# Issuing the dispatch's indexed transfers in groups of four, each held for the shared experts' progress

## What was changed

Ahead of the first transfer of each group of four, except the very first, GpSimd waits until `hid_used` has reached seven eighths of the number of the transfer, that is three and a half steps a group rounded down, and at most `starts[routed_at[0]] - 2 * TURN`, which is 168 - 8 = 160 steps. There are 47 such waits.

```diff
                     for n in range(N):
                         top = ROWS[n % TILES]
+                        if n % 4 == 0 and n + N * k:
+                            pool.wait_ge(hid_used, min((n + N * k) * 7 // 8, starts[routed_at[0]] - 2 * TURN))
                         pool.indirect_dma_start(out=slots, out_offset=bass.IndirectOffsetOnAxis(
                             ap=places[0:top, k, n:n + 1], axis=0), in_=rows[0:top, n, :], in_offset=None
                             ).then_inc(scattered, 16)
```

## The program it belongs to

```python
def _L1_ffn_ref(x, gate_w, gate_b, sw1, sb1, sw2, sb2, rw1, rb1, rw2, rb2):
    B, S, D, F, E, NS, K = (2, 512, 128, 512, 8, 2, 2)
    t = x.reshape(-1, d)
    hs = jax.nn.gelu(jnp.einsum('td,nfd->ntf', t, sw1) + sb1[:, None, :], approximate=False)
    shared = jnp.einsum('ntf,ndf->td', hs, sw2) + sb2.sum(axis=0)
    probs = jax.nn.softmax(t @ gate_w.T + gate_b, axis=-1)
    top_v, top_i = jax.lax.top_k(probs, K)
    cw = jnp.zeros_like(probs).at[jnp.arange(T)[:, None], top_i].add(top_v)
    hr = jax.nn.gelu(jnp.einsum('td,efd->etf', t, rw1) + rb1[:, None, :], approximate=False)
    oe = jnp.einsum('etf,efd->etd', hr, rw2) + rb2[:, None, :]
    routed = jnp.einsum('etd,te->td', oe, cw)
    return (shared + routed).reshape(b, s, d)
h = h + _L1_ffn_ref(_layernorm(h, axis=-1), ...)
```

## The kernel as it stood

| | |
|---|---|
| time, median of 3 runs | 3233.26 us (3231.79 to 3234.27) |
| profiled execution, its own time | 3231.56 us |
| span of its records | 3229.8 us |
| TensorE busy in the span | 2803.3 us (87%) |
| VectorE, ScalarE, GpSimd busy | 2396.7, 1872.7, 1008.8 us |
| mean granted TensorE clock | 0.934 of full speed |

### One profiled run, no edit

One profiled execution on the slowest core, in us unless ns is written; L12 is line 12 of the kernel. 1 busy time (PEld: TensorE's weight loads), 2 busy tenths in 40 slices (PEclk: granted clock), 3 DMA queues, 4 the chain that ended last, 5 costly groups with the idle time before them and its releaser, 6 DMA issues. The chain is left out here.

```text
span 3229.8 us, 56269 instructions
## 1 busy us (share of the span) xinstructions
PE 2803.3 (87%) x16922; PEld 2238.2 (69%) x16922; DVE 2396.7 (74%) x4399; ACT 1872.7 (58%) x3098; POOL 1008.8 (31%) x873
## 2 busy tenths in 40 slices
PE   8975999999999999419999999588854799799994
PEld 8975666665666665318999999588844688688883
DVE  4544888888888886787999999367737666577776
ACT  3343466666666666308888888244422577577773
POOL 0033000000000000204555555233302577466664
PEclk9988899999999999759999999699977899899997
DMA  1138454354344341002332222230040211277767
GB/s 51 33 139 276 63 67 59 50 65 61 48 64 62 51 61 23 27 7 82 89 86 85 85 90 86 71 122 0 0 157 14 89 47 48 86 241 239 251 194 228
DMA packets 149262, 290.48 MB, mean 90 GB/s; under 512 B 23006, under 2 KB 77981, under 8 KB 142220
## 3 DMA queue, kind: packets, MB, share of 16 engines
q1 hardware_dynamic: 135564, 264.13, 33.5%
q0 software_dynamic: 13568, 24.75, 2.3%
HBM read 203.15 MB, written 87.11 MB: 90 GB/s over the span
## 5 line engine op out<-in xcount | busy, mean ns | idle before, releaser
L840 DVE TENSOR_REDUCE part_max<-to_dve 128x1 f32<-128x374 f32 (+1 forms) x1536 | 744.1, 540 | 163.3 <-PE to_dve L750 148.7
L902 ACT ACTIVATE probs<-score 128x748 f32<-128x748 f32 x768 | 579.7, 794 | 404.0 <-PE score L770 402.5
L750 PE MATMUL to_dve<-k_stack,q_stack 127*128 127x374 f32 (+1 forms) x1536 | 509.3, 377 | 31.4 <-DMA k_stack<-k_parts 31.3
L750 PEld LDWEIGHTS to_dve<-k_stack,q_stack 127*128 127x128 f32 (+1 forms) x1536 | 272.3, 189 | 300.1 <-DVE part_max L840 252.5
L2458 DVE TENSOR_TENSOR m_hid_lo<-m_hid,m_hid_hi 128x512 fp32r<-128x512 f32 x408 | 288.9, 709 | 162.3 <-ACT m_hid_hi L2431 161.6
L770 PE MATMUL score<-q_stack,k_stack 128*128 128x374 f32 x1536 | 394.7, 339 | 0.0
L1357 DVE TENSOR_TENSOR f_hid_lo_c<-f_hid_c,f_hid_hi_c 128x748 fp32r<-128x748 f32 x256 | 350.0, 1376 | 42.6 <-ACT f_hid_hi_c L1340 40.4
L680 POOL TENSOR_TENSOR h<-h,o_rows 128x256 f32 (+2 forms) x96 | 49.3, 530 | 945.1 <-DVE o_rows L863 945.1
L1253 POOL TENSOR_TENSOR f_acc_c<-f_acc_c,f_gate_c 128x748 f32<-128x748 f32 x112 | 253.0, 2258 | 259.6 <-DVE f_gate_c L1373 259.3
L786 PE MATMUL o_sum<-probs,v_sb 128*17 128x374 f32 (+1 forms) x3072 | 315.8, 483 | 16.4 <-ACT o_cols L893 14.0
L1335 ACT ACTIVATE f_hid_c<-f_up_c,c_b 128x374 f32<-128x374 f32 x512 | 268.6, 571 | 76.2 <-DVE f_hid_lo_c L1357 51.9
(11 more groups left out here) (412 smaller groups left out, 6168.1 us busy)
## 6 DMA issues: line engine op xcount, KB each, us to landing
m_weights<-e_records SPq DMA_DIRECT2D x54, 1028.0 KB, 7.0
f_gate_c<-c_gates SPq DMA_DIRECT2D x128, 374.0 KB, 3.4
q_stack<-q_parts SPq DMA_DIRECT2D x128, 187.0 KB, 5.5
k_stack<-k_parts SPq DMA_DIRECT2D x128, 187.0 KB, 9.4
e_slots<-blank SPq DMA_DIRECT2D x54, 260.0 KB, 3.7
m_row_in<-e_slots SPq DMA_DIRECT2D x54, 260.0 KB, 3.1
m_weights<-e_sums SPq DMA_DIRECT2D x16, 640.0 KB
e_records<-rec_parts SPq DMA_DIRECT2D x16, 512.0 KB, 3.7
```

Source lines behind the costliest of these rows:

```text
L750: last = pe.matmul(ring[bank][0:ROWS[c], 0:HALF], q_stack[its_slot][0:MAX_ROW, head, c * P:c * P + ROWS[c]], k_stack[its_slot][0:MAX_ROW, ...
L840: dve.tensor_reduce(part_max[0:ROWS[c], head, c, half:half + 1], ring[bank][0:ROWS[c], 0:HALF], AX.X, ALU.max).then_inc(used, 1)
L902: act.activation(probs[:, s % 2, head, :, :], score[e % 2][:, :, 0:HALF], ACT.Exp).then_inc(prob_done, 1)
```

## On the chip

The kernel needs nearly the same time, 0.13% more.

| | before | after |
|---|---|---|
| time, median of 24 runs | 3232.52 us (3229.29 to 3236.09) | 3236.35 us (3233.4 to 3240.51) |
| ratio | | 1.0013, 95% interval 1.0007 to 1.0019 |
| profiled execution, span | 3229.8 us | 3234.0 us |
| first to last start of the 192 transfers | 261.80 us | 265.57 us |
| busy time of the 192 transfers | 199.4 us | 195.1 us |

The kernel became 3.8 us slower, which is within 0.2%. Single runs scatter by some 7 us, and other stages have a part in it: in the profiled execution after the change the dispatch begins 1.78 us later, before the change has any effect. Behind TensorE's pause the rest of the kernel took 1.3 us less than before (439.9 against 441.2 us). So the pause of TensorE, taken inside one execution, leaves these stages out, and it grew by 3.72 us.

What follows compares the result with a forecast made beforehand. The prediction took GpSimd's dispatch to bound the kernel where the change acts. It summed 3233.3 us, 6.3 us of delay at the start and 1 us for satisfied waits to 3240.5 us, range 3234 to 3245 us.

Steps and rivals of the forecast that it cites:

- The path and the place of the hold: GpSimd's 192 transfers release TensorE; the delay arises at the start, as group two waits for step seven, at 2538.3 us.
- the class it held likeliest: Whole kernel: slower by over 0.2%, chance 0.54, against 0.41 for within 0.2% and 0.05 for faster by over 0.2%.
- a later last transfer is paid in full: End of the dispatch: each microsecond by which the last transfer starts later is paid in full, TensorE having stood still 16.53 us.
- gates hold only at the start: Dispatch: gates open every 5.28 us, four transfers take 5.48 us, so only the start is held, by 6.2 to 6.5 us.
- What 47 waits cost: Between transfers on GpSimd: some hundredths of a microsecond per satisfied wait, 0 to 2.8 us in all, 1 in the sum.
- the delay would hardly be made up: Rest of the dispatch: later gates open ahead of the shifted transfers, so the 6.2 to 6.5 us of delay hardly shrink.
- shrinking transfers: Gated groups: stretched transfers (1.19 against 0.96 us) shrink, gates set the pace, about 3228.5 us; faster by over 0.2% given 0.05.

## Looking back

### Why the prediction was right, and which term was off

**The main cause.** The dispatch is the path to the end of the stage, and the change holds it back at its start for a TensorE that begins late. Transfer 4 (counted from 0) used to start about 5 us after the first one; now it waits for three steps of the shared experts, 6.0 us beyond the usual gap of 0.30 us. With that one gate alone, and 46 waits removed, the kernel took 3236.26 us (ratio 1.0016, 1.0007 to 1.0025), as much as the changed kernel's 3236.35 us (1.0013, 1.0007 to 1.0019). With all thresholds a chunk (eight steps) higher the first gate held 12.4 us longer and TensorE's pause before the routed rows was 12.8 us longer.

The forecast was 3240.5 us, in a range of 3234 to 3245 us, and 3236.35 us were measured. The path and the place of the hold were right; the size was not, and the class it held likeliest, slower by over 0.2%, didn't come.

**That a later last transfer is paid in full** held: the last transfer came 3.8 us later relative to the first, TensorE's pause grew from 16.53 to 20.25 us, and the median by 3.8 us.

**That gates hold only at the start** held. The forecast read 6.2 to 6.5 us of delay at transfer 8 from the end of step seven; measured were 6.0 us at transfer 4 and 0.5 us more at transfer 8. It missed four small holds at transfers 16 to 40, 1.44 us together, since it set the gates' pace (5.28 us a group) against a mean of 5.48 us for four transfers that contains stretched ones and the gap of 3.2 us ahead of transfer 111, while the first gated groups ran at about 5.1 us.

**What 47 waits cost** was put at 0 to 2.8 us, with 1 in the sum. The gaps it was estimated from (0.28 us behind a wait, 0.30 us without one) gave no such cost. With 45 waits that are met before their group comes, the kernel took 1.0003 of the time before (0.9994 to 1.0012), and the gaps between transfers summed to 63.4 us against 63.3 us. The cost is nil: the wait disappears in the 0.30 us that lie between transfers anyway.

**That the delay would hardly be made up** was the step that failed. Of 7.95 us held, 4.2 us didn't reach TensorE's pause; the transfers took 195.1 us instead of 199.4 us. Measured against VectorE's work (the last `m_made`, the addition of the bias, in this stage), the changed kernel's transfers were 5.5 us later than before at transfer 95, 4.1 us at transfer 124 and 3.8 us at the last. The forecast had named shrinking transfers as its rival, but as something that gating in groups would do, and it read them from a 1.19 us of the very first transfer, which stays at 1.19 us even where no other is stretched; the sum held none of it. The run with one gate shows that grouping isn't needed for it: there the transfers took 197.3 us, and TensorE's pause was 20.15 us, as with all 47.

The mechanism lies in VectorE. A transfer that starts with 0.2 to 0.3 us left of the running subtraction `m_hid_lo` takes 1.09 us on average, with 0.3 to 0.4 us left 1.22 us, and with less than 0.2 us left or none running 0.97 us. With that subtraction cut to 8 of 512 columns in this stage (the rest of the low part left zero), no gates, 81 of 82 stretched transfers were gone, TensorE's pause fell from 16.53 to 2.66 us, and the one execution took 3218.34 us against a median of 3232.76 us. The page "SBUF — State Buffer" of the Trainium skill, section "SBUF: two separate sides", says that VectorE and GpSimd share a pair of ports that whichever starts first holds for its whole instruction, and counts VectorE operations with two SBUF inputs among those that take it, though only against a GpSimd operation that reads SBUF. `m_hid_lo` has two such inputs; whether an indexed transfer counts as such a reader no run here shows. The trace agrees in so far as a transfer loses time to what is left of a subtraction already running (but not to less than 0.2 us). It doesn't show the reverse: the subtraction took 0.68 to 0.69 us also where it began inside a transfer.

This also sets how much is made up. A stretched transfer and its gap take 1.10 + 0.30 = 1.40 us, which is the spacing of four of the eight subtractions in a chunk, so the transfers are drawn along behind them: in the free run nine fall on each chunk of 12.08 us, with the start of `m_made` (VectorE's addition of the bias to the chunk's product, once a chunk) 0.41 to 0.45 us into a transfer in chunk after chunk. Transfers that are behind it catch up: in the changed kernel `m_made` started 0.02, 0.16, 0.29, 0.39 and 0.42 us into a transfer from the second chunk to the sixth. So many transfers had started when the given `m_made` began:

| `m_made` | 1 | 2 | 5 | 10 | 14 | 20 (last of the stage) | pause, us |
|---|---|---|---|---|---|---|---|
| before | 14 | 23 | 50 | 95 | 127 | 181 | 16.53 |
| 45 waits, all met early | 15 | 24 | 51 | 96 | 128 | 182 | 15.16 |
| changed kernel | 9 | 19 | 46 | 91 | 124 | 178 | 20.25 |
| the gate at transfer 4 alone | 10 | 19 | 46 | 91 | 124 | 178 | 20.15 |
| all thresholds a chunk higher | 4 | 9 | 37 | 82 | 114 | 168 | 33.09 |

The changed kernel and the one with a single gate held for 7.95 and 6.6 us in their traces, were both four transfers late by the second `m_made` and three at the end, and cost the same. The fourth place is regained between transfers 96 and 124, where two long gaps (2.4 us for the landings of the first choice, 3.2 to 3.5 us of unknown cause) break the rhythm; with all thresholds a chunk higher it is not regained. At the end each transfer more or less counts one unstretched transfer and its gap, 0.96 + 0.30 = 1.26 us: one early gave 1.4 us of pause, three late 3.7 and 3.6 us, thirteen late 16.6 us. That the rhythm comes from the subtraction is borne out by the kernel with 8 columns, where it is gone. That it returns after any hold, and which way the two long gaps turn out, is read from one trace of each kernel, and the pause already differs by one transfer between the two kernels without a hold. The split of the 3.8 us into three transfers is therefore less certain than the slowdown itself.

In the sum, 7.3 us more than before were forecast and 3.8 us measured. The difference of 3.5 us is accounted for within 0.2 us: the transfers got shorter by 4.3 us and the waits didn't cost their 1 us, while the holds (7.95 us) were 1.65 us longer than the 6.3 us of the sum, and 4.3 + 1 - 1.65 = 3.65 us.

### What to carry to other kernels

Where a stream of equal transfers is itself the path, a gate that ties it to another engine holds it back and gave nothing here in return, and it costs most at the start, if that engine starts later than the stream: compare the gate's time and the free start for the first groups, one by one. Before pricing a shift of such a stream, lay it beside VectorE's timeline: if its members are stretched by a regular VectorE operation, a hold is not paid one for one, and the stretch may be the larger prize (here 13.9 us of TensorE's pause in a kernel that leaves part of the computation out, against 3.7 us for the change). The chain that ended last can move from one engine to another because a wait was written down, not because time went there: with waits that are all met early GpSimd's share in it fell from 7% to 2%.

### What the runs showed of the hardware

A GpSimd wait on a semaphore that was already reached added nothing between indexed transfers: 0.30 us with it and without it, over 45 waits. An indexed transfer issued by GpSimd took 0.97 us on average when no two-input VectorE subtraction from on-chip memory was under way at its start, and 1.22 us when 0.3 to 0.4 us of one were left; with subtractions of 512 columns instead of 8 the 192 transfers took 13.6 us more in sum. Transfers and subtractions without any semaphore between them settled into a fixed rhythm through this, nine transfers to eight steps, and after a hold at the start returned to it within one to five chunks; with subtractions of 8 columns there was no such rhythm. Ahead of transfer 111 GpSimd's queue stood still for 3.2 to 3.6 us in all six traces, for a reason that nothing here shows.
